# Second expert layer: hi and lo weight parts side by side in one 512-column matmul, with part of the small work moved to ScalarE and GpSimd

### What is the reference?

```python
def _moe_forward(x, Wfc_s, bfc_s, Wproj_s, bproj_s, Wr, Wfc, bfc, Wproj, bproj):
    xf = x.reshape(Bb * Tt, C)                                   # 2048 x 256
    shared = new_gelu(xf @ Wfc_s + bfc_s) @ Wproj_s + bproj_s    # 256 -> 1024 -> 256
    probs = jax.nn.softmax(xf @ Wr, axis=-1)
    topk_p, topk_i = jax.lax.top_k(probs, TOP_K)
    topk_p = topk_p / jnp.sum(topk_p, axis=-1, keepdims=True)
    ...
    for e in range(N_EXPERTS):
        h = new_gelu(xf @ Wfc[e] + bfc[e]) @ Wproj[e] + bproj[e]
        routed = routed + h * gate[:, e:e + 1]
    return (shared + routed).reshape(Bb, Tt, C)

x = x + jnp.tanh(g_xattn[0]) * _L0_xattn_ref(_layernorm(x), ctx_1024, ctx_1024, mask, Wq, bq, Wk, bk, Wv, bv)
x = x + jnp.tanh(g_ffn[0]) * _L0_ffn_ref(_layernorm(x), Wfc_s, ..., bproj)
```

### Which lines change?

In the second layer the hi and lo parts of the weights now lie side by side (`pj_parts`), so that one matmul of 512 columns multiplies `ht_hi` by both; the product with the low part lands in the upper half of the bank. A chunk then takes two matmuls (512 and 256 columns) in place of three (256 each); the columns are the same in number. The two halves of the bank have to be added when the result is taken out. In routed blocks ScalarE copies the upper half to SBUF (`y_low`), VectorE adds it to the lower half, and GpSimd adds the bias over both tiles before the scatter. In shared blocks VectorE does two additions for each tile, first the bias, then the upper half. The low parts of the last of the four pairs of weight chunks are made by GpSimd instead of VectorE in every load. The declarations of the new semaphores are left out below.

```diff
--- before.py
+++ after.py
@@ -63,6 +63,7 @@
 HID = 4 * D
 HC = HID // P
 PAIRS = HC // 2
+PJ_DVE = PAIRS - 1
 TOPK = 2
 BT = 2
 BN = BT * P
@@ -202,7 +203,7 @@
         top_i = sb("top_i", [P, TILES, NE], mybir.dt.uint32)
         top_f = sb("top_f", [P, TOPK, TILES])
         chosen = sb("chosen", [P, TOPK, TILES, NE])
-        pj_hi, pj_lo = [sb("pj_hi_0", [P, HC, D], FP32R)], [sb("pj_lo_0", [P, HC, D], FP32R)]
+        pj_parts = [sb("pj_parts_0", [P, HC, 2, D], FP32R)]
         raw_fc.append(sb("raw_fc_1", [P, KC, HID]))
         raw_pj.append(sb("raw_pj_1", [P, HC, D]))
         h_f = sb("h_f", [P, PAIRS, 2, BN])
@@ -233,9 +234,10 @@
         dst_row = sb("dst_row", [P, QS], mybir.dt.uint32)
         src_row = sb("src_row", [P, QS], mybir.dt.uint32)
         y_sb = sb("y_sb", [P, 2, BT, D])
+        y_low = sb("y_low", [P, BT, D])
         b2_now = sb("b2_now", [P, 2, D])
-        pj_hi.append(sb("pj_hi_1", [P, HC, D], FP32R))
-        pj_lo.append(sb("pj_lo_1", [P, HC, D], FP32R))
+        pj_parts.append(sb("pj_parts_1", [P, HC, 2, D], FP32R))
+        pj_hi, pj_lo = ([w[:, :, a, :] for w in pj_parts] for a in range(2))
 
         table = ExitStack()
         row_hot = table.enter_context(nc.sbuf_tensor("row_hot", [P, TOPK, TILES, P], FP32R))
...
@@ -471,7 +477,8 @@
                 load_fc(1, wfc[bass.ds(e, 1)])
 
                 e = expert(1)
-                sp.wait_ge(pj_ready, PAIRS)
+                sp.wait_ge(pj_ready, PJ_DVE)
+                sp.wait_ge(pj_last, 1)
                 load_pj(0, wproj[bass.ds(e, 1)])
                 sp.wait_ge(fc_ready, PAIRS)
                 load_fc(0, wfc[bass.ds(e, 1)])
@@ -479,7 +486,8 @@
                 def body(t, par, weights=None):
 
                     pj, fc = weights() if weights else (shared_pj, shared_fc)
-                    sp.wait_ge(pj_ready, (t + 2) * PAIRS)
+                    sp.wait_ge(pj_ready, (t + 2) * PJ_DVE)
+                    sp.wait_ge(pj_last, t + 2)
                     load_pj(1 - par, pj)
                     sp.wait_ge(fc_ready, (t + 2) * PAIRS)
                     load_fc(1 - par, fc)
@@ -577,11 +585,19 @@
                 nc.gpsimd.tensor_copy(b2_now[:, par, :], b2_all[:, bass.ds(e, 1), :]).then_inc(biases_set, 1)
 
 
+            def last_pj_low(load):
+
+                slot, chunks = load % 2, slice(2 * PJ_DVE, 2 * PAIRS)
+                pool.wait_ge(pj_his, (load + 1) * PAIRS)
+                nc.gpsimd.tensor_tensor(pj_lo[slot][:, chunks, :], raw_pj[slot][:, chunks, :], pj_hi[slot][:, chunks, :].bitcast(FP32), ALU.subtract)\
+                  .then_inc(pj_last, 1)
+
             pool.wait_ge(ld_b2, 32)
             for par in range(2):
                 set_biases(par, NE, True)
 
 
+            last_pj_low(0)
             pool.wait_ge(gap_ready, 1)
             nc.gpsimd.tensor_tensor(e_gap[:, :], e_const[:, :], gap[:, :], ALU.pow).then_inc(e_gap_ready, 1)
 
@@ -592,6 +608,11 @@
                     nc.gpsimd.indirect_dma_start(out=xr[:, i, :], out_offset=None, in_=x_rows,
                                                  in_offset=bass.IndirectOffsetOnAxis(ap=src_row[:, BT * t + i:BT * t + i + 1], axis=0),
                                                  bounds_check=TILES * P - 1, oob_is_err=False).then_inc(xr_in, 16)
+
+            def add_bias(t, par):
+
+                nc.gpsimd.tensor_tensor(y_sb[:, par], y_sb[:, par], b2_now[:, par:par + 1, :].to_broadcast([P, BT, D]), ALU.add).then_inc(biased, 1)
+                pool.wait_ge(biased, t + 1)
 
             def scatter_z(t, par):
 
@@ -613,6 +634,8 @@
                     gather_x(t)
 
                 pool.wait_ge(y_evac, (t + FIRST) * BT)
+                if t >= 2:
+                    add_bias(t - 2, par)
                 if t < BLOCKS:
                     e = pool.value_load(block_e[0:1, t:t + 1], min_val=0, max_val=NE - 1)
                     set_biases(par, e)
@@ -620,6 +643,8 @@
                     set_biases(par, NE)
                 if t >= 2:
                     scatter_z(t - 2, par)
+                if t <= BLOCKS:
+                    last_pj_low(t + 1)
 
 
         @block.tensor
@@ -845,10 +870,14 @@
                     pe.wait_ge(y_evac, n * BT + i + 1)
                     for c in range(HC):
                         if i == 0 and c % 2 == 0:
-                            pe.wait_ge(pj_ready, load * PAIRS + c // 2 + 1)
+                            if c // 2 < PJ_DVE:
+                                pe.wait_ge(pj_ready, load * PJ_DVE + c // 2 + 1)
+                            else:
+                                pe.wait_ge(pj_last, load + 1)
                             pe.wait_ge(h_ready, n * PAIRS + c // 2 + 1 + H0)
-                        for j, (h, w) in enumerate(((ht_hi, pj_hi), (ht_hi, pj_lo), (ht_lo, pj_hi))):
-                            last = mm(y_bank[i][:, 0:D], h[:, c, i * P:(i + 1) * P], w[slot][:, c, :], start=c == 0 and j == 0, stop=c == HC - 1 and j == 2)
+                        tokens = slice(i * P, (i + 1) * P)
+                        mm(y_bank[i][:, :], ht_hi[:, c, tokens], pj_parts[slot][:, c].rearrange("p a n -> p (a n)"), start=c == 0, stop=False)
+                        last = mm(y_bank[i][:, 0:D], ht_lo[:, c, tokens], pj_hi[slot][:, c, :], start=False, stop=c == HC - 1)
                     last.then_inc(y_full, 1)
 
             def block_of(n, load, slot, next_x):
@@ -1039,8 +1068,18 @@
                              bias=b1_now[:, par, 2 * p + c:2 * p + c + 1])
                 last.then_inc(h_act, 1)
 
-            def block_of(n, par, biases, following=None, next_x=True):
-
+            def low_halves(n):
+
+                for i in range(BT):
+                    act.wait_ge(y_full, n * BT + i + 2)
+
+                    act.wait_ge(y_evac, n * BT + i + 1)
+                    A(y_low[:, i, :], y_bank[i][:, D:2 * D], ACT.Copy).then_inc(y_copied, 1)
+
+            def block_of(n, par, biases, following=None, next_x=True, after_routed=False):
+
+                if after_routed:
+                    low_halves(n - 1)
                 if following:
 
                     act.wait_ge(y_full, n * BT + 1)
@@ -1070,12 +1109,12 @@
             split_x(1)
             for n in range(1, FIRST):
                 block_of(n, n % 2, None, (1, 1) if n == FIRST - 1 else None)
+            block_of(FIRST, ODD, 3, (0, 2))
             with act.Fori(0, (BLOCKS - 1) // 2) as i:
-                block_of(i * 2 + FIRST, ODD, i * 2 + 3, (0, i + 2))
-                block_of(i * 2 + 1 + FIRST, 1 - ODD, i * 2 + 4, (1, i + 2))
-            block_of(FIRST + BLOCKS - 1, ODD, BLOCKS + 2, (0, (LOADS + 1) // 2))
+                block_of(i * 2 + 1 + FIRST, 1 - ODD, i * 2 + 4, (1, i + 2), after_routed=True)
+                block_of(i * 2 + 2 + FIRST, ODD, i * 2 + 5, (0, i + 3), after_routed=True)
             for n in range(FIRST + BLOCKS, NBLOCKS):
-                block_of(n, n % 2, biases_of(n), None, n < NBLOCKS - 1)
+                block_of(n, n % 2, biases_of(n), None, n < NBLOCKS - 1, n == FIRST + BLOCKS)
 
 
         @block.vector
@@ -1300,6 +1339,8 @@
             body(GROUPS - 2, 0, 2, True, True)
             body(GROUPS - 1, 1, 2, False)
             def pj_low(p, load, slot):
+                if p >= PJ_DVE:
+                    return
                 dve.wait_ge(pj_his, load * PAIRS + p + 1)
                 chunks = slice(2 * p, 2 * p + 2)
                 V.tensor_tensor(pj_lo[slot][:, chunks, :], raw_pj[slot][:, chunks, :], pj_hi[slot][:, chunks, :].bitcast(FP32), ALU.subtract)\
@@ -1325,9 +1366,19 @@
                 dve.wait_ge(dv, count[0] + count[1])
                 V.tensor_tensor(ht_lo[:, pair, :], h_f[:, p], ht_hi[:, pair, :].bitcast(FP32), ALU.subtract).then_inc(h_ready, 1)
 
-            def outputs(n, par, i):
+            def outputs(n, par, i, biases=None):
                 dve.wait_ge(y_full, n * BT + i + 2)
-                V.tensor_tensor(y_sb[:, par, i, :], y_bank[i][:, 0:D], b2_now[:, par, :], ALU.add).then_inc(y_evac, 1)
+                if biases is None:
+                    dve.wait_ge(y_copied, (n - FIRST) * BT + i + 1)
+                    V.tensor_tensor(y_sb[:, par, i, :], y_bank[i][:, 0:D], y_low[:, i, :], ALU.add).then_inc(y_evac, 1)
+                    return
+                dve.wait_ge(biases_set, biases)
+                V.tensor_tensor(y_sb[:, par, i, :], y_bank[i][:, 0:D], b2_now[:, par, :], ALU.add).then_inc(y_halves, 1)
+                dve.wait_ge(y_halves, halves(n) + i + 1)
+                V.tensor_tensor(y_sb[:, par, i, :], y_sb[:, par, i, :], y_bank[i][:, D:2 * D], ALU.add).then_inc(y_evac, 1)
+
+            def halves(n):
+                return (n if n < FIRST else n - BLOCKS) * BT
 
             def add_shared(n, par):
 
@@ -1364,11 +1415,10 @@
                     dve.wait_ge(z_out[par], stored * 16 * BT)
                 if job_last:
                     job_last()
-                dve.wait_ge(biases_set, biases)
-                outputs(n, par, 0)
```

(18 more changed lines are left out.)

### What did one profiled run look like?

How to read it: one execution, slowest core, us unless ns; L and a number is a source line. 1 busy time by engine, 2 the same in 40 slices (tenths; PEclk the granted TensorE clock), 3 DMA queues, 4 the chain that set the end, 5 groups by cost and what they waited for, 6 DMA issues and landing times.

```text
span 605.7 us, 14079 instructions
## 1 busy us (share of the span) xinstructions
PE 565.1 (93%) x4557; PEld 521.0 (86%) x4557; DVE 488.8 (81%) x1062; ACT 379.3 (63%) x1143; POOL 157.3 (26%) x186
## 2 busy tenths in 40 slices
PE   5979899899998979899999999999999999999994
PEld 4667677677776759899999999999999999999993
DVE  3777767677687687967989989998998998899588
ACT  2578786777787862225667757766776776776230
POOL 2211000000010012002335435444543544442100
PEclk9989999999999998899999999999999999999998
DMA  8561000061001011061577666767757767761462
GB/s 229 177 184 79 19 1 19 5 196 59 0 18 35 3 36 37 18 244 71 169 249 240 196 217 232 228 195 231 244 182 226 242 209 212 220 218 36 132 207 95
DMA packets 68262, 84.95 MB, mean 140 GB/s; under 512 B 10181, under 2 KB 59205, under 8 KB 68101
## 3 DMA queue, kind: packets, MB, share of 16 engines
q1 hardware_dynamic: 63813, 74.30, 37.6%
q0 software_dynamic: 4416, 10.24, 5.8%
HBM read 73.19 MB, written 13.16 MB: 143 GB/s over the span
## 4 chain that ended last, share of the span: by engine, by line
PE 60%; issue 29%; DVE 8%; POOL 1%; DMA 1%; ACT 0%; SPq 0%; POOLq 0%; ACTq 0%; DVEq 0%
PE scores L837 19%; PE products_pv L851 14%; PE turned L851 14%; PE turned L837 6%; PE turned L823 2%; DVE X L1526 1%; DMA w<-in_L_xattn_Wv_dram 1%; DVE ht_lo L1326 1%; DVE pj_lo L1305 1%; POOL kb L567 1%; PE turned L680 1%; PE misc L897 1%; PE misc L648 0%; PE scores L634 0%; DVE negmax L1135 0%
## 5 line engine op out<-in xcount | busy, mean ns | idle before, releaser
L945 ACT ACTIVATE prob<-scores,negmax 128x154 f32<-128x154 f32 x256 | 97.1, 396 | 41.5 <-DVE negmax L1135 41.2
L1038 ACT ACTIVATE h_f<-scores,b_now 128x256 f32<-128x256 f32 x186 | 78.2, 472 | 60.4 <-PE scores L837 40.7
L837 PE MATMUL scores<-rows_turned_hi,fc_hi 128*128 128x256 f32 x372 | 104.0, 279 | 0.0
L837 PE MATMUL scores<-rows_turned_hi,fc_lo 128*128 128x256 f32 x372 | 103.6, 279 | 0.0
L837 PE MATMUL scores<-rows_turned_lo,fc_hi 128*128 128x256 f32 x372 | 103.6, 278 | 0.0
L975 ACT ACTIVATE pj_hi<-raw_pj 128x512 fp32r<-128x512 f32 x100 | 60.2, 628 | 68.9 <-PE turned L851 68.9
L1326 DVE TENSOR_TENSOR ht_lo<-h_f,ht_hi 128x512 fp32r<-128x512 f32 x124 | 85.7, 691 | 3.4
L1135 DVE TENSOR_REDUCE negmax<-scores 128x3 f32<-128x462 f32 (+1 forms) x96 | 55.2, 580 | 31.7 <-PE scores L700 30.8
L851 PE MATMUL products_pv<-pj_hi,ht_hi 128*128 128x256 f32 x248 | 74.5, 300 | 2.6 <-DVE ht_lo L1326 2.5
L592 POOL DMA_INDIRECT rows<-x_rows,src_row x46 | 48.3, 1050 | 89.2 <-issue 47.7
L851 PE MATMUL products_pv<-pj_hi,ht_lo 128*128 128x256 f32 x248 | 71.4, 288 | 0.0
(11 more groups left out here) (189 smaller groups left out, 1494.9 us busy)
## 6 DMA issues: line engine op xcount, KB each, us to landing
raw_pj<-in_L_ffn_Wproj_dram SPq DMA_DIRECT2D x46, 512.0 KB, 4.7
raw_fc<-in_L_ffn_Wfc_dram SPq DMA_DIRECT2D x23, 1024.0 KB, 5.0
v_blocks<-zeros SPq DMA_DIRECT2D x4, 640.0 KB, 7.5
vs<-v_blocks SPq DMA_DIRECT2D x4, 640.0 KB, 4.6
z_of_choice<-z_rows SPq DMA_DIRECT2D x4, 640.0 KB, 8.3
X<-in_x_dram SPq DMA_DIRECT2D x8, 256.0 KB, 5.1
x_rows<-y SPq DMA_DIRECT2D x8, 256.0 KB, 2.2
raw_fc<-in_L_ffn_Wfc_s_dram SPq DMA_DIRECT2D x2, 1024.0 KB, 5.9
```

Of the source, the lines that this page charges most:

```text
L837: last = mm(h_bank[p][:, c * BN:(c + 1) * BN], w[:, k, hid], xx[:, k, :], start=k == 0 and i == 0, stop=k == KC - 1 and i == 2)
L945: last = A(prob[:, n, h * KV:(h + 1) * KV], s_bank[u % S_BANKS][:, (h - h0) * KV:(h - h0 + 1) * KV], ACT.Exp, bias=negmax[:, par, j, hf, h ...
L1038: last = A(h_f[:, p, c, :], h_bank[p][:, c * BN:(c + 1) * BN], ACT.Gelu_apprx_tanh, bias=b1_now[:, par, 2 * p + c:2 * p + c + 1])
```

### How long did it take before?

| | |
|---|---|
| median time (3 runs) | 606.06 us (605.56 to 606.34) |
| time of the profiled execution | 607.49 us |
| its span, first to last instruction | 605.7 us |
| mean granted TensorE clock | 0.985 |
| TensorE busy | 565.1 us (93%) |
| VectorE busy | 488.8 us (81%) |
| ScalarE busy | 379.3 us (63%) |
| GpSimd busy | 157.3 us (26%) |
| chain that ended last: TensorE / issue / VectorE | 60% / 29% / 8% |

### What happened to the run time?

New time over old: 1.1351, so slower.

The changed kernel takes 687.39 us (median of 4 runs, 686.38 to 689.14) beside 605.81 us for the kernel before on the same chip: a ratio of 1.1351, with a 95% interval of 1.1322 to 1.1379. It is 81.6 us slower, where 3 us faster was forecast.

The account below looks back on a forecast made before the run. The prediction took TensorE to bound the routed blocks, busy for all of 50 us. Its sum was 606.06 - 5.9 + 1.0 + 0.9 + 0.7 = 602.8 us, with a range of 599.8 to 608.0.

Parts of the forecast that it names:

- GpSimd has room: Routed blocks: GpSimd, busy 23.20 of 50 us, can take the added operations; no cost was put on this.
- The strongest way to the other side: Routed blocks: loop over ScalarE's copy and VectorE grows 0.35 us beyond TensorE's work, costing 8 us, giving 610 us; slower: 0.19.
- the copy and the later start: Routed blocks: ScalarE's copy starts VectorE's next block about 0.45 us later, nearly absorbed; 1 us in all.
- The gain of the joined matmuls: Second layer: 16 fewer matmuls a block, 0.012 us each, save 0.19 us a block, 5.9 us over 31 blocks.
- The two additions of VectorE in the last shared block: Last shared block: two more VectorE additions of 0.43 us lie open after TensorE, costing 0.9 us.
- Those in the first shared blocks: First shared blocks: VectorE's added additions, where routing also fills VectorE, cost about 0.7 us.
- the rest of the sum: Whole kernel: the forecast's terms, 5.9 us gained against 1.0, 0.9 and 0.7 us added; GpSimd's operations had no term.

### Why was the prediction wrong?

**The main cause.** The two operations that the change gave to GpSimd, the bias addition and a quarter of the low parts of the second layer's weights, hold VectorE up while they run, and VectorE's work lies in a loop with TensorE that had almost no slack: in one block of the kernel before, the last low part of the hidden values (`ht_lo`) was ready at 358.95 us, and TensorE's first matmul on that pair of chunks began at 359.31. With both operations off GpSimd (VectorE makes all low parts of the weights, the bias of the routed blocks is left out) and the rest of the change kept, the kernel took 609.03 us beside 608.13 us for the one before (ratio 1.0015); with the bias alone on GpSimd 646.29 us; with the low part alone 645.11 us; with both 687.39 us (beside 605.81). An added GpSimd operation on tiles of its own, in every second routed block, with a copy in the others, cost the old kernel 17.5 us (624.70 beside 607.25), though nothing waits for either. So it is neither a dependence nor moved work, but the two engines at the same time.

**How the chip did it.** A GpSimd subtraction or addition of two 128x512 float32 tiles in SBUF took 1.3 us or more, and the VectorE operation beside it lasted longer by 1.1 to 1.7 us: a cast 1.95 in place of 0.42 us, an `ht_lo` 2.38 in place of 0.69 us, two weight parts together 2.39 in place of 1.28 us. The hold seems to go both ways: in the two blocks read, the bias addition took 1.67 and 1.84 us where its shortest took 1.29, and it was recorded as beginning during or together with a two-input operation of VectorE of 0.68 us that kept its length.

The Trainium skill, page "SBUF — State Buffer", section "SBUF: two separate sides", says that the pair of ports that the two engines share is an exclusive lock, "not a bandwidth split", and that the loser waits for the other's whole instruction. By that rule VectorE's casts, as operations that can run in a two-port mode, and its subtractions, with two inputs in SBUF, are both exposed, and the trace agrees: beside 1.30 us of GpSimd the cast grew by 1.5 us, and beside 1.32 us the subtraction grew by 1.7 us. The page also says that whichever starts first gets the pair; the rows here are less plain on that, since the `ht_lo` that was stretched is recorded as begun at 409.43 us and GpSimd's operation at 409.94 us, and the profile's times on GpSimd are rough.

**The step that failed: "GpSimd has room".** The prediction read 23.20 busy of 50 us on GpSimd as room for the two new operations, and gave them no price. GpSimd indeed had the time, and finished before anyone needed its results. The price was paid by VectorE, which was busy for 44.66 of 50 us and stood between the layers of TensorE. There was a hint in the profile before: GpSimd's copy of one bias row, 128x256, took 856 ns in the mean, and the shortest of them 392 ns. In the changed kernel, where it falls on another moment of VectorE's, the same copy took about 590 ns. So GpSimd was probably being held up already.

**The strongest way to the other side was the wrong one.** It named the loop over ScalarE's copy of the upper half of the bank and put 610 us on it. The loop was the right one, TensorE, VectorE's low parts, TensorE again, but what lengthened it was not the copy. With the copy and VectorE's later start kept and GpSimd's operations gone, a routed block lasted 11.61 us; with the joined matmuls and no copy, 11.54 us. So the copy and the later start cost 0.08 us a block or 1.8 us over 23, where 1 us was put down.

**Why the loss was so large.** The loop takes each hold nearly in full: 1.43 us a block for the low part (13.04 beside 11.61) and 1.75 us for the bias (13.36), which give 33 and 40 us over 23 blocks, where the totals grew by 36 and 37. For the low part that is the 1.4 us by which one cast grew. For the bias it is 1.1 us on the two weight parts beside it and 0.6 us spread over VectorE's other work in SBUF. With both, the total grew by 78 us, about 5 more than the two alone. TensorE's gaps then reach 1.6 us, and in about every second block a second cost follows: behind such a gap TensorE runs at the lower clock level (granted clock 0.51, that is 1.2 GHz, from 423.8 to 427.2 us), though behind the same gap one block earlier it was 1.00 (408 to 412 us). The blocks are mostly of two kinds, about 14.5 and 16.0 us. The clock from 330 to 580 us was 0.95 in this kernel and 1.00 in both with one operation alone, so this part exists only with both. If all blocks lasted 14.45 us instead of 15.11, the kernel would be about 15 us faster; that is worked out from the traces and was not tried.

**The terms of the sum.** The gain of the joined matmuls was put at 0.19 us a block and 5.9 us in all, by a cost of 0.012 us that each matmul was taken to have whatever its width. Alone in the old kernel they gave 3.0 us in all (604.24 beside 607.25, ratio 0.9943) and shortened a routed block by 0.16 us (11.54 beside 11.70). That is near the 0.19 of the forecast by luck, since taking matmuls away saved nothing as such: the second tile's 24 matmuls of 256 columns took 2.83 us, and the 8 of 512 and 8 of 256 columns that replaced them took 2.82. The starts from which it was worked out do not give one value either: 0.12 us less the 0.107 of 256 columns is 0.013, and 0.20 less the 0.193 of 462 columns is 0.007. The 0.16 us come from a longer kind of block (first layer, 48 matmuls, 5.66 us in place of 5.46) that was every second one in the old kernel and is absent with the joined matmuls; why stays open. And one block at the start of the experts ran partly at the lower clock level (0.62 from 268 to 272 us, where the old kernel had 1.00) and gave 1.9 us back.

The two additions of VectorE in the last shared block were put at 0.9 us, and the stretch behind the last turned rows is indeed 0.9 us longer with them (26.56 us with neither operation on GpSimd, beside 25.65 with the joined matmuls alone). Those in the first shared blocks were put at 0.7 us; the four blocks there took 62.3 us beside 60.7 in the same two kernels, one execution of each. With GpSimd's two operations gone the kernel was 0.9 us slower than the one before, within the uncertainty, where 3.3 us faster was forecast: the rest of the sum was about 4 us too good.

### What carries over to other kernels?

Before work is moved to GpSimd, look at what VectorE does in the same microseconds, and not at how idle GpSimd is: an operation of GpSimd that reads SBUF is to be charged to VectorE at its full length, if VectorE is then casting in SBUF or reading two SBUF tiles. It is free only where VectorE has slack to the next thing that waits for it, and here one tensor_tensor of GpSimd, of 1.3 us or more, cost 1.1 to 1.75 us a block. Fewer matmuls of the same columns in all are not to be counted as a gain before the distance between their starts is read at both widths. To find such a hold in a trace, compare the mean duration of operations that the diff does not touch.

### What did the runs show of the hardware that was not expected?

- A VectorE operation beside a GpSimd tensor_tensor of 128x512 float32 grew by 1.4 to 1.7 us where it was a cast or an `ht_lo`, more than the 1.3 us that GpSimd's own record shows. Beside a GpSimd copy of 128x512 (0.64 us) a cast grew from 0.42 to 1.15 us.
- Matmuls of 256 columns started 0.12 us apart, and one of 512 columns held the next start off for 0.23 us: 24 and 16 matmuls with the same columns took 2.83 and 2.82 us. The same 48 matmuls of the first layer took 5.46 us in one block and 5.66 in the next, at a clock of 1.00 in both.
- In the changed kernel, where TensorE waited up to 1.7 us at a time, its clock was at the 1.2 GHz level for 3.4 us in the block read, and fell in about every second block. Where it waited at most 0.4 us (bias alone on GpSimd) or 0.9 us (low part alone), the clock from 330 to 580 us was 1.00.
